# Gate and up of a gated feed-forward layer in seven block products instead of eight

### What does this kernel compute?

```python
x = L0_attn_x                                   # (4, 2048, 2048) float32
x = x + attn(layernorm(x), w_aq, w_ak, w_av, w_ao)
x = x + ffn(layernorm(x), wq_gate, s_gate, wq_up, s_up, wq_down, s_down)

def qlinear(x, wq, scale):                      # wq: integers 0 to 255
    W = (wq.astype(float32) - 128.0) * scale[:, None]
    return einsum('bsd,hd->bsh', x, W)
def ffn(x, ...):                                # 2048 -> 5632 -> 2048
    gate = silu(qlinear(x, wq_gate, s_gate))
    up = qlinear(x, wq_up, s_up)
    return qlinear(gate * up, wq_down, s_down)
```

### What does the change do?

The 44 hidden tiles of gate and of up are taken as 44 sets: set q covers hidden tiles 2(q//2) and 2(q//2)+1 of gate (q even) or up (q odd). Weights are seen as 2 x 2 blocks (two hidden tiles, two halves of the input features), activations as 2 x 2 blocks (two halves of the features, two halves of the tokens), and the set's 2 x 2 output blocks are made from seven block products of 8 matmuls each (the scheme of Strassen and Winograd), in the order 2, 5, 1, 4, 3, 7, 6, over the eight PSUM banks in a ring. The sums of activation blocks are made once (`x_sums`, VectorE). The five sums of weight blocks are made for each set (`weight_piece`, VectorE), in one run, before VectorE takes up the products of the set ahead of it; ScalarE subtracts the zero point, up to two sets ahead (`dequantize`). VectorE joins the products into the four output blocks (`cs`, float), with products 2 and 5 copied out of PSUM by ScalarE (`keep`). SiLU and the scaled product then run on half tiles of 512 tokens. The down stage waits for the last sets' outputs and uses the banks in another order.

```diff
...
+PLACE = (2, 5, 1, 4, 3, 7, 6)
+WSTART = {1: 6144, 2: 5120, 3: 0, 4: 3072, 5: 4096, 6: 2048, 7: 1024}
+NSET = HCN
+DBANK = (6, 1, 7, 2, 0, 3, 4, 5)
+def m_bank(q, k):
+    return (7 * q + PLACE.index(k) + 2) % 8
...
-    wt = [at(f"d_wt{i}", (64, 68, 72, 76, 184, 188, 192, 196)[i], [128, MCN * 128], BF16)
-          for i in range(8)]
-    guT = [at(f"d_gu{i}", 2 * i if i < 32 else 80 + 2 * (i - 32), [128, 1024], BF16)
+    xs1 = at("d_xs1", 64, [128, 8 * 512], BF16)
+    xs6 = at("d_xs6", 72, [128, 8 * 512], BF16)
+    xs7 = at("d_xs7", 184, [128, 8 * 512], BF16)
+    wset = [at(f"d_ws{i}", (192, 80, 94)[i], [128, 7168], BF16) for i in range(3)]
+    guT = [at(f"d_gu{i}", 2 * i if i < 32 else 144 + 2 * (i - 32), [128, 1024], BF16)
            for i in range(HCN)]
-    gsil = [at(f"d_gsil{i}", 104 + 4 * i, [128, 1024], F32) for i in range(2)]
-    wd = [at(f"e_wd{i}", (144, 148, 152, 156, 200)[i], [128, 4 * 512], BF16) for i in range(5)]
-    rsl = [at(f"e_rsl{t}", 160 + 2 * t, [128, 512], F32) for t in range(OWN)]
-    sdb = at("e_sdb", 176, [128, M], F32)
-    ost = [at(f"e_ost{t}", 112 + 2 * t, [128, 512], F32) for t in range(OWN)]
+    gsil = [at(f"d_gsil{i}", 168 + 2 * i, [128, 512], F32) for i in range(4)]
+    ed = [at(f"d_ed{i}", 176 + 2 * i, [128, 512], F32) for i in range(2)]
+    cs = [at(f"d_cs{i}", (180, 182, 108, 110)[i], [128, 512], F32) for i in range(4)]
...
-        for i in range(2 * HCN):
-            if i == 4:
-                q.wait_ge(o_done, 2 * HEADS)
-                q.wait_ge(xln_done, NT)
-            if i >= 8:
-                q.wait_ge((g_mm, u_mm)[i % 2], (i - 8) // 2 + 1)
-            q.dma_start(wt[i % 8].ap(), dwgu[i]).then_inc(wt_in[i % 8], 16)
-        q.wait_ge(r_done, 4 * OWN)
+        q.wait_ge(o_done, 2 * HEADS)
+        q.wait_ge(xln_done, NT)
+        for i in range(NSET):
+            if i == 1:
+                q.wait_ge(ao_mm, NPC)
+            if i >= 3:
+                q.wait_ge(m_mm[6], i - 2)
+            for r in range(2):
+                q.dma_start(wset[i % 3].ap()[:, r * 2048:(r + 1) * 2048],
+                            dwgu[2 * (2 * (i // 2) + r) + i % 2]).then_inc(ws_in[i % 3], 16)
...
-        def ffn_in(hc, w, pieces, signal):
-            b0 = (4 if hc % 2 else 0) + 2 * w
-            for mc in range(MCN):
-                for p in pieces:
-                    mm = e.matmul(bank(b0 + p), wt[(2 * hc + w) % 8].ap()[:, mc * 128:(mc + 1) * 128],
-                                  x2T.ap()[:, mc * 1024 + p * 512:mc * 1024 + (p + 1) * 512],
-                                  start=(mc == 0), stop=(mc == MCN - 1))
-            if signal:
-                mm.then_inc((g_mm, u_mm)[w], 1)
-        e.wait_ge(deq_done, 2)
-        e.wait_ge(r_done, 4 * OWN - 1)
+        x2 = x2T.ap()
+        moving = {
+            1: lambda c: xs1.ap()[:, c * 512:(c + 1) * 512],
+            2: lambda c: x2[:, c * 1024:c * 1024 + 512],
+            3: lambda c: x2[:, c * 1024 + 512:(c + 1) * 1024],
+            4: lambda c: x2[:, (8 + c) * 1024:(8 + c) * 1024 + 512],
+            5: lambda c: x2[:, (8 + c) * 1024 + 512:(9 + c) * 1024],
+            6: lambda c: xs6.ap()[:, c * 512:(c + 1) * 512],
+            7: lambda c: xs7.ap()[:, c * 512:(c + 1) * 512],
+        }
+        def product(q, k):
+            n, w0 = PLACE.index(k), WSTART[k]
+            if n and q:
+                e.wait_ge((s2_done, s5_done, t1_done, c21_done, c12_done, c11_done)[n - 1], q)
+            elif q >= 2:
+                e.wait_ge(c22_done, q - 1)
+            for c in range(8):
+                mm = e.matmul(bank(m_bank(q, k)), wset[q % 3].ap()[:, w0 + c * 128:w0 + (c + 1) * 128],
+                              moving[k](c), start=(c == 0), stop=(c == 7))
+            mm.then_inc(m_mm[k], 1)
+        e.wait_ge(ws_done, 5)
+        e.wait_ge(r_done, 27)
         e.wait_ge(t2_ev, 8)
-        ffn_in(0, 0, (0,), False)
-        ffn_in(0, 1, (0,), False)
+        product(0, 2)
         transpose_x2(OWN - 1)
+        e.wait_ge(t2_ev, 2 * OWN)
         e.wait_ge(r_done, 4 * OWN)
-        e.wait_ge(t2_ev, 2 * OWN)
-        ffn_in(0, 0, (1,), True)
-        ffn_in(0, 1, (1,), True)
-        for hc in range(1, HCN):
-            for w in range(2):
-                e.wait_ge(deq_done, 2 * hc + w + 1)
-                if hc >= 2:
-                    e.wait_ge((silu_done, gu_done)[w], hc - 1)
-                ffn_in(hc, w, (0, 1), True)
+        product(0, 5)
+        e.wait_ge(xs_done, 16)
+        product(0, 1)
+        e.wait_ge(xs_done, 18)
+        product(0, 4)
+        e.wait_ge(xs_done, 20)
+        for k in (3, 7, 6):
+            product(0, k)
+        for q in range(1, NSET):
+            e.wait_ge(ws_done, 5 * (q + 1))
+            for k in PLACE:
+                product(q, k)
...
+                    e.wait_ge(gu_done, 2 * HCN - 4)
+                    e.wait_ge(c22_done, NSET - 1)
+                elif t < 8:
+                    e.wait_ge((t1_done, s2_done, c21_done, s5_done, c12_done, c11_done,
+                               c22_done)[t - 1], NSET)
+            elif mc4 == 0 and hcg == NGRP - 2 and hh == 0 and t == 0:
+                e.wait_ge(gu_done, 2 * HCN)
+            return e.matmul(bank(DBANK[t]), guT[hc].ap()[:, t * 128:(t + 1) * 128],
...
+        def dequantize(q, i):
+            if i == 0:
+                s.wait_ge(ws_in[q % 3], 32 * (q // 3 + 1))
+            half = wset[q % 3].ap()[:, i * 2048:(i + 1) * 2048]
+            s.activation(half, half, AF.Identity, bias=zpv.ap()).then_inc(wz_done, 1)
         for k in range(OWN):
+            if k == 4:
+                dequantize(0, 0)
+                dequantize(0, 1)
...
-        for hc in range(HCN):
-            s.wait_ge(g_mm, hc + 1)
-            if hc >= 2:
-                s.wait_ge(gu_done, hc - 1)
-            s.activation(gsil[hc % 2].ap(), bank(4 if hc % 2 else 0, 2), AF.Silu,
-                         scale=sgt.ap()[:, hc:hc + 1]).then_inc(silu_done, 1)
+        def silu(p, i, row):
+            if p:
+                s.wait_ge(gu_done, 4 * (p - 1) + i + 1)
+            s.activation(gsil[i].ap(), cs[i].ap(), AF.Silu,
+                         scale=sgt.ap()[:, 2 * p + row:2 * p + row + 1]).then_inc(silu_done, 1)
+        def keep(q, k, i, readers, done):
+            s.wait_ge(m_mm[k], q + 1)
+            if q:
+                s.wait_ge(readers, q)
+            if q % 2:
+                s.wait_ge(silu_done, 4 * (q // 2) + i + 1)
+            elif q:
+                s.wait_ge(gu_done, 4 * (q // 2 - 1) + i + 1)
+            s.copy(cs[i].ap(), bank(m_bank(q, k))).then_inc(done, 1)
+        for q in range(NSET):
+            keep(q, 2, 0, f_done, s2_done)
+            keep(q, 5, 1, h_done, s5_done)
+            if q % 2 == 0:
+                if q == 0:
+                    s.wait_ge(r_out[1], 16 * OWN // 2)
+                s.wait_ge(c21_done, q + 1)
+                silu(q // 2, 0, 1)
+                s.wait_ge(c12_done, q + 1)
+                silu(q // 2, 1, 0)
+            if q == 0:
+                dequantize(1, 0)
+                dequantize(1, 1)
+            if q + 2 < NSET:
+                dequantize(q + 2, 0)
+                dequantize(q + 2, 1)
+            if q % 2 == 0:
+                s.wait_ge(c11_done, q + 1)
+                silu(q // 2, 2, 0)
+                s.wait_ge(c22_done, q + 1)
+                silu(q // 2, 3, 1)
...
-        def dequantize(i):
-            v.wait_ge(wt_in[i % 8], 16 * (i // 8 + 1))
-            v.tensor_scalar(wt[i % 8].ap(), wt[i % 8].ap(), -128.0, None,
-                            ALU.add).then_inc(deq_done, 1)
+        def weight_piece(q, i):
+            w = wset[q % 3].ap()
+            dst, one, two, op = (
+                (4096, 0, 1024, ALU.add), (5120, 2048, 3072, ALU.add), (6144, 0, 3072, ALU.add),
+                (1024, 1024, 3072, ALU.subtract), (2048, 2048, 0, ALU.subtract))[i]
+            v.wait_ge(wz_done, 2 * q + (1 if i == 0 else 2))
+            if i >= 3:
+                v.wait_ge(ws_done, 5 * q + 2)
+            v.tensor_tensor(w[:, dst:dst + 1024], w[:, one:one + 1024], w[:, two:two + 1024],
+                            op).then_inc(ws_done, 1)
+        def x_sums(j):
+            def part(m, half):
+                return bass.AP(x2T, 8 * 1024 * m + 512 * half + 128 * j,
+                               [[MCN * 1024, 128], [1024, 8], [1, 128]])
+            def new(t):
+                return bass.AP(t, 128 * j, [[8 * 512, 128], [512, 8], [1, 128]])
+            v.wait_ge(t2_ev, 2 * (j + 5))
+            v.tensor_tensor(new(xs1), part(0, 0), part(1, 1), ALU.add).then_inc(xs_done, 1)
+            v.tensor_tensor(new(xs7), part(1, 0), part(1, 1), ALU.add).then_inc(xs_done, 1)
+            v.wait_ge(xs_done, 5 * j + 2)
+            v.tensor_tensor(part(1, 0), part(1, 0), part(0, 0), ALU.subtract).then_inc(xs_done, 1)
+            v.tensor_tensor(new(xs6), part(0, 0), part(0, 1), ALU.add).then_inc(xs_done, 1)
+            v.wait_ge(xs_done, 5 * j + 4)
```

(126 more changed lines are left out.)

### Where does the old version spend its time?

One profiled execution on the slowest core, in us unless ns is written; L12 is line 12 of the kernel. 1 busy time (PEld: TensorE's weight loads), 2 busy tenths in 40 slices (PEclk: granted clock), 3 DMA queues, 4 the chain that ended last, 5 costly groups with the idle time before them and its releaser, 6 DMA issues.

```text
span 1534.1 us, 19688 instructions; the slowest of 8 cores (1527.4 to 1534.1 us)
## 1 busy us (share of the span) xinstructions
PE 1465.9 (96%) x7280; PEld 689.7 (45%) x7280; DVE 524.2 (34%) x915; ACT 408.6 (27%) x542; POOL 125.2 (8%) x208
## 2 busy tenths in 40 slices
PE   3599999999998999999999999999999999999998
PEld 2254444444444444444444444444444444444443
DVE  3675456666664344111111111111111203131313
ACT  5664177777777233200000000000000000000000
POOL 0000011111111000000000000000001000000000
PEclk9899999999999999999999999999999999999999
DMA  9932133333206942644444444444546045767662
GB/s 246 251 112 42 16 57 56 55 56 56 54 1 93 238 148 100 165 83 70 82 71 81 74 77 79 73 83 69 83 70 116 7 69 126 136 137 124 135 126 69
DMA packets 40123, 145.09 MB, mean 95 GB/s; under 512 B 4960, under 2 KB 5088, under 8 KB 35808
## 3 DMA queue, kind: packets, MB, share of 16 engines
q0 software_dynamic: 24768, 90.19, 35.5%
q1 hardware_dynamic: 15264, 53.66, 11.1%
HBM read 217.23 MB, written 16.78 MB: 153 GB/s over the span
## 4 chain that ended last, share of the span: by engine, by line
PE 88%; DMA 4%; DVE 3%; ACT 3%; issue 2%; SPq 0%; DVEq 0%; ACTq 0%
PE ps L492 40%; PE ps L523 20%; PE ps L363 7%; PE ps L460 6%; PE ps L344 4%; DMA a_xst<-x_kv 4%; PE ps L414 3%; PE ps L392 3%; PE ps L329 2%; PE ps L425 2%; ACT a_PT L626 2%; DMA c_xo<-x_kv 1%; DVE s_qmx L754 1%; DVE s_bn L666 1%; PE ps L309 1%
## 5 line engine op out<-in xcount | busy, mean ns | idle before, releaser
L492 PE MATMUL ps<-c_x2T,d_wt 128*128 128x512 bf16 x2816 | 608.1, 379 | 1.7 <-ACT c_x2T L650 1.7
L492 PEld LDWEIGHTS ps<-c_x2T,d_wt 128*128 128x128 bf16 x2816 | 275.5, 98 | 333.9 <-issue 1.9
L523 PE MATMUL ps<-e_wd,d_gu 128*128 128x512 bf16 x1408 | 304.1, 379 | 1.6 <-DVE d_gu L857 1.6
L857 DVE SCALAR_TENSOR_TENSOR d_gu<-ps,s_sut,d_gsil 128x1024 bf16<-128x1024 f32 x44 | 56.5, 1284 | 502.7 <-PE ps L492 502.7
L523 PEld LDWEIGHTS ps<-e_wd,d_gu 128*128 128x128 bf16 x1408 | 137.7, 98 | 167.9 <-issue 2.1
L659 ACT ACTIVATE d_gsil<-ps,s_sgt 128x1024 f32<-128x1024 f32 x44 | 49.1, 1115 | 545.2 <-PE ps L492 545.2
L626 ACT ACTIVATE a_PT<-ps,s_nbq 128x1024 bf16<-128x1024 f32 x192 | 169.0, 900 | 62.0 <-PE ps L392 57.7
L363 PE MATMUL ps<-a_xlT,a_wq 128*128 128x512 bf16 x512 | 130.3, 379 | 0.5 <-DVE s_qmx L754 0.5
L460 PE MATMUL ps<-a_wo,a_oT 128*128 128x512 bf16 x512 | 111.8, 379 | 0.0
L290 POOL DMA_DIRECT2D d_wt<-w_gu x88 | 46.9, 536 | 647.4 <-PE ps L492 620.6
L850 DVE TENSOR_SCALAR e_wd<-e_wd 128x2048 bf16<-128x2048 bf16 x44 | 30.2, 692 | 199.9 <-DMA e_wd<-w_d 199.9
(11 more groups left out here) (66 smaller groups left out, 827.6 us busy)
## 6 DMA issues: line engine op xcount, KB each, us to landing
d_wt<-w_gu POOLq DMA_DIRECT2D x88, 512.0 KB, 5.1
e_wd<-w_d POOLq DMA_DIRECT2D x44, 512.0 KB, 5.4
a_xst<-x_kv SPq DMA_DIRECT2D x16, 1024.0 KB, 16.7
a_wq<-w_q POOLq DMA_DIRECT2D x16, 512.0 KB, 6.2
a_wo<-w_o POOLq DMA_DIRECT2D x16, 512.0 KB, 8.3
c_xo<-x_kv SPq DMA_DIRECT2D x8, 1024.0 KB, 8.4
r_buf<-c_rt SPq DMA_DIRECT2D x8, 1024.0 KB, 4.9
e_rsl<-r_buf SPq DMA_DIRECT2D x32, 256.0 KB, 7.4
```

The lines of the kernel that those rows point to most:

```text
L492: mm = e.matmul(bank(b0 + p), wt[(2 * hc + w) % 8].ap()[:, mc * 128:(mc + 1) * 128], x2T.ap()[:, mc * 1024 + p * 512:mc * 1024 + (p + 1) * ...
L523: return e.matmul(bank(t), guT[hc].ap()[:, t * 128:(t + 1) * 128], wd[i % 5].ap()[:, hh * 512:(hh + 1) * 512], start=(hc == 0), stop=(hc = ...
L857: v.scalar_tensor_tensor(guT[hc].ap(), bank(6 if hc % 2 else 2, 2), sut.ap()[:, hc:hc + 1], gsil[hc % 2].ap(), ALU.mult, ALU.mult).then_in ...
```

### How long did it take before?

| | |
|---|---|
| time, median of 3 | 1537.52 us |
| profiled execution: time, span of the slowest core | 1535.72 us, 1534.1 us |
| granted TensorE clock, all cores | 0.994 to 0.997 |
| PE busy | 1465.9 us (96%) |
| DVE busy | 524.2 us (34%) |
| ACT busy | 408.6 us (27%) |
| share of the ended-last chain: gate and up matmuls, down matmuls | 40%, 20% |
| DVE product of gate and up, 128x1024 from float, x44 | 1284 ns each |
| stretch 900 to 1200 us: PE, DVE, ACT busy | 300.00, 54.74, 24.09 us |

### What was expected?

TensorE was taken to bound gate and up: 76.0 us saved by fewer matmuls, less stalls of 5.2 and 4.7 us, gives 66 us, 1537.5 - 66 = 1471.5 us; predicted 1473 us, range 1464 to 1496.

### What happened to the run time?

The edit saved 4.3% of the run time.

The changed kernel takes 1471.48 us (median, 1471.4 to 1472.85), the kernel before 1537.5 us; the ratio is 0.957, 95% interval 0.955 to 0.960. Forecast were 1473 us, in a range of 1464 to 1496. The saving is 66.0 us by these medians and 64.3 us between the two profiled executions (1535.72 and 1471.4 us); with the runs of the experiments the kernel before took 1536.9 and 1535.2 us, so it is known to 1 or 2 us only.

A forecast was written before the change was run, and what follows sets the result against it.

The forecast's parts named there:

- The main cause: Gate and up on TensorE: 56 matmuls per set in place of 64, 352 fewer at 0.216 us, 76.0 us saved.
- what the two stalls cost: TensorE in gate and up: 5.2 us idle while the last tile is normalised, 4.7 us waiting ahead of set 1.
- the clock behind it: TensorE after each stall: no term in the forecast, which priced matmuls at 0.216 us, full granted clock.
- The stall while the last token tile is normalised: TensorE in gate and up: 8 matmuls to do there in place of 32, so about 5.2 us of idling.
- The stall ahead of set 1: TensorE after set 0: waits about 4.7 us, VectorE's last sum 0.8 us and five weight sums 3.8 us.
- VectorE beside the path: Gate and up: VectorE needs about 22.5 us per pair of sets, TensorE 24.2 us, so VectorE fits, nearly full.
- the handing over: VectorE in gate and up: 0.1 us added in each dependent step, included in the 22.5 us per pair.
- The place of the sums: VectorE's weight sums in gate and up: only set 1's were said to come behind the previous set's outputs, about 4.7 us.
- the missing wait at down: Start of the down stage: forecast said down stays as it is, with no term in the sum.

### Why the prediction came so close, and which of its steps failed

**The main cause, as forecast.** Seven block products in place of eight take away 352 matmuls of 0.216 us, 76.0 us in all, and TensorE's count of matmuls sets the time of gate and up. The stage shrank from 612.3 to 548.1 us on the profiled cores, and the rest of the kernel stayed as it was (308.5 and 308.4 us for down). With one of the seven products done twice in each set, and nothing else altered, the kernel took 1546.3 us, 74.8 us more than the changed kernel's 1471.5 us, and its stage 76.2 us more. That shows the count of matmuls to be the cause at its full price.

**The step that failed: what the two stalls cost.** The forecast priced each stall at its length, 5.2 + 4.7 = 9.9 us, and put the clock behind it at nothing. They cost 12.7 us on core 2: 4.05 + 4.76 us of standing still, and 3.9 us because after each some 10 matmuls came at 0.43 us in place of 0.216 us, with a granted clock of 0.51. The sum for core 2: 548.1 us, less 532.1 us for 2464 matmuls at the pitch of before (608.1 / 2816 us), 1.3 us of transposes, 4.05 + 4.76 us of stalls and 1.99 us of waiting for the transposed tile, leaves 3.9 us for it. The Trainium skill (TensorE: Matmul & The Clock Gate, section "Wait — 56ns, not 53.3ns?") gives a start-to-start of 426.7 ns for 512 columns at the low clock; the trace agrees with 0.43 us. With ScalarE's passes and VectorE's sums for set 1 made early, the second stall went and the kernel took 1464.6 us, 6.9 us less, where the stall alone would give 4.8 us.

**The stall while the last token tile is normalised: mis-sized.** Forecast were 5.2 us, counted up to the start of the transposes at 620.21 us in the trace of before. But there the transposes were waiting for TensorE itself: ScalarE's scaling had ended at 616.91 + 2.09 = 619.00 us. With less work ahead of them they start earlier, and the stall is 4.05 us. It should have been counted to the end of the scaling, the true releaser.

**The stall ahead of set 1: the size right, by two errors that cancel.** Forecast 4.7 us, made up of the last sum of set 0 and five weight sums on VectorE; measured 4.76 us. But the five sums take 3.1 us where 3.8 us were forecast, and in the middle of them VectorE waits 0.72 us for ScalarE, which has not yet subtracted the zero point from set 1's second half; the forecast had no ScalarE in this step. Where ScalarE is done in time, with one product repeated or with the sums of every set put behind it, the same stall takes 3.95 and 4.06 us. The closeness of this term is luck.

**VectorE beside the path: right, with more room than forecast.** The forecast was 22.5 us of VectorE per pair of sets against TensorE's 24.2 us. The trace has 19.1 us busy, and 20.2 us with its waits for ScalarE and for itself, 24.2 less the 4.0 us of room found below. The term that was mis-sized is the handing over: the forecast added 0.1 us to each dependent sum of 0.69 us, but sums whose inputs are older than the sum just ahead start 0.60 us apart; the one that waits for its direct forerunner has a gap of 0.17 us. The Trainium skill (VectorE: DVE Perf Modes, section "Two Vector instructions with no wait between them") says that a held instruction starts only when every earlier VectorE instruction has finished. By its rule these sums, which all start at the same partitions, aren't held, and the trace agrees: five of 686 ns each take 3.10 us. With five sums more in each set, 6.2 us per pair, only 46 of 130 us reached the time (1517.4 us), which leaves 4.0 us of room in a pair of 24.2 us.

**The place of the sums.** The forecast took it as given that the sums, made at the head of the set before, are ready in time. This carries the change: with the same work behind each set, TensorE waited 43 times, 211.0 us in all, the granted clock between 900 and 1150 us fell to 0.86 on average, and the kernel took 1760.7 us, slower than before the change by 15%, though VectorE was busy only 128.33 of 250 us.

**Why the total came out close all the same.** Forecast: 76.0 - 5.2 - 4.7 = 66 us. In the stage: 76.0 - 4.05 - 4.76 - 3.9 for the clock, and some 1.1 us back: 1.6 us which TensorE waited at the start of down before the change (core 3, below) and no longer does, less 0.5 us more in the transposes and the wait behind them.

```profile
1225.63 14.62 PE L523 MATMUL ps<-e_wd,d_gu 128*128 128x512 bf16 x67 [1.61 <-DVE d_gu L857]
```

That is 64.4 us, against 64.2 us read from the trace. The error in the first stall and the missing wait at down (1.2 + 1.1 us in favour) offset more than half of the forgotten clock (3.9 us against); the closeness of the total, 1473 forecast to 1471.5 measured, owes something to that. That the forecast's own sum, 1471.5 us, falls on the measured median is luck too, since the time before is known to 1 or 2 us only.

### What carries over to other kernels?

Where TensorE is busy at 99% of a stage, fewer matmuls are worth their full pitch, even if the other engines take on over 500 us of work for it, as long as that work keeps ahead: count each engine per round, and then ask at which point of its in-order queue the work for the next round stands. Average room means nothing for a sum that stands behind the last result of a round: the same five sums cost nothing ahead of it and 289 us behind it. Where the work ahead of a stall is ScalarE's and VectorE's in turn, follow both queues. Price a stall of TensorE of 4 us or more in this kernel at some 2 us above its length (1.3 to 2.9 us in these traces).

### What was not expected of the hardware?

- TensorE's granted clock fell to 1.2 GHz (0.51 in the windows) after stalls of 4.05 and 4.76 us, for 6 to 12 matmuls on the eight cores, and with 42 more stalls of 4.1 to 6.1 us it cost about 80 us. With five more sums on VectorE the stretch from 900 to 1150 us has waits of 0.6 to 1.6 us in it (20 of 250 us), and the clock stayed at 1.00.
- The same stall costs unequally: where repeats filled the first stall, behind 0.61 us of idling, 16 transposes and 1.82 us of idling, eight matmuls took 1.89 us on some cores and 3.2 to 3.5 us on others, in each of two executions. Behind the 4.76 us stall that followed in one of these executions 16 matmuls took 4.9 to 6.6 us, and behind the shorter one of 3.95 us, with the eighth product put back, 6.4 to 6.5 us on six cores, where 3.6 us is full speed. What decides it for a core stays open.
- Bf16 sums of 128x1024 on VectorE last 0.69 us by the profile, and start 0.60 us apart where none waits; float sums of 128x512, the same.
- ScalarE takes 1991 ns to add a constant to 128x2048 bf16 in place, where VectorE took 685 ns before the change; with 126.61 of 250 us busy ScalarE had the room for it.
